# A decoder layer in one launch: places of its steps per group of heads, a second queue at the start, FFN pieces held back at the end

## The chip, the cores and the metric

The kernel runs on 1 core of one Trainium2 chip. The time is the device time of one launch in microseconds. The engines are TensorE (PE, matrix products), VectorE (DVE), ScalarE (ACT), GpSimd (POOL) and SyncE (SP, which here only starts transfers). Each engine takes its instructions strictly in the order in which they were written; engines wait for each other on semaphores.

## What is computed

A pre-norm decoder layer for a batch of 8, 512 tokens, width 512, 16 heads of 32, with a feed forward of 1536:

```python
x = x + _L0_attn_ref(_layernorm(x), Wv, bv, Wo, bo)        # q = k = v = x @ Wv.T + bv; softmax; @ Wo.T + bo
x = x + _L0_xattn_ref(ctx, _layernorm(x), b, seq_len)      # keys, values = halves of ctx; no projections
x = x + _L0_ffn_ref(_layernorm(x), w_gate, w_up, w_down)   # silu(x @ gate.T) * (x @ up.T) @ down.T, int weights
```

Cross-attention adds a bias `b` per key and masks keys at or past `seq_len`. All softmax scores are 512 x 512 per head.

## The kernel before, in words

**Planner.** `layout()` builds one list of steps, and every engine walks this same list and emits its part of each step (`walk(do)`). So the place of a step in the list fixes its order on every engine. The list is cut in slots. A batch has a period of 168 slots: 64 for self-attention (`SA`, 4 groups of 4 heads, 16 slots each: 4 key tiles by 4 heads), 40 in the middle (`MID`), 64 for cross-attention (`CA`). `sa_slot`, `mid_slot` and `ca_slot` turn a place within a batch into a slot. Inside a slot the order is: the row maximum (`maxima`), the exponential (`probs`), the `AFTER` steps, the `OTHER` steps, and FFN pieces.

**Attention.** Each unit is done twice. `maxima`: TensorE writes scores to `score_a` (L723), VectorE takes their negated row maximum (L1062, `negmax`). `shift` and `shift_row` turn the maxima of a group into a row of `q_stack`. `probs`: TensorE writes the transposed, shifted scores to `score_b` (L739), ScalarE takes the exponential (L919). Both score tiles have two buffers: a product waits for the reader of the one two before. The maxima run ahead of the exponentials by `LEAD` slots (22 or 30). `values` multiplies by the values. Row sums are made by GpSimd over key tiles (`sum_first`, `sum_third`, `sum_last`, two adds each, L1173, L1197, L1190 or L1187) and closed by `denom` on TensorE (L771). With `SUMS` "p" GpSimd makes all three pairs of adds into `acc`; with "n" it makes two, and `denom` runs over `acc` and `probs[:, 3]`. `sum_first` of a group waits for the `denom` before it.

In self-attention `divide` (VectorE: four reciprocals L1077, then a product), `fold`, `fold_lo`, `out_proj`, `out_add` and LN2 (`stats`, `rstd`, `scale`, `norm`, `norm_lo`) follow for the group's token tile; then `queries` fills `q_stack` by transfer. In cross-attention `den_copy`, `back_d`, `back_r`, `back_o` and `back_add` add the result to `res`. LN3 follows after the last group, early in the self-attention of the next batch: `stats` waits for the last `back_add` (L1207, GpSimd), `scale` writes `xn`, which has two buffers.

**Feed forward.** The FFN of batch b is cut in 64 pieces (`ffn_pieces`): per half of the tokens 24 gate/up pieces of 8 products and 8 down pieces of 6. `layout` lays them greedily into the slots of batch b + 1 from slot `FIRST_FFN` = 27 on: each slot adds `LEVEL` to `room` (kept within `ROOM` = 400 either way) and takes off the weights of the steps already there; a piece is put when

```python
if ((room >= weight // 2 or slot >= sa_slot(B, FIRST_FFN))
        and (not begins or max(held[slot], held[slot + 1]) < BANKS)):
```

Weights are TensorE's time in units (200 for a gate/up piece, 300 for a down piece, 50 for one score product). `work` has three PSUM banks (`BANKS`), taken by `claim` and given back by the releasing step; a gate/up bank is released by `silu` on VectorE.

**Start.** `first` is the list before slot 0: LN1 of batch 0, the projection, `stack_proj` (copies into `k_stack` and `q_stack` by transfers of SP), `tables` (small rows for the mask, and the low part of Wo), `add_bo`. TensorE waits before anything for `row99_in`, a transfer into row 99 of `k_stack`. The raw `wv` and `wo` are split in a high part by ScalarE (`weight_hi`, L844) and a low part by VectorE (`weight_lo`, L978).

## Time and profile before

| | us |
|---|---|
| median of 3 runs | 1873.61 (1871.11 to 1877.1) |
| profiled execution | 1870.67 |
| its span, first to last instruction | 1868.9 |
| mean granted TensorE clock | 0.961 of full |

The span is what the views divide up. Times in them are microseconds from its start; a window's row gives its start and end, its length, for PE, PEld (weight loads), DVE, ACT and POOL the busy time and, in brackets, the instructions, then the granted clock of TensorE, the share of time for which the transfer engines were busy and their rate. In a timeline the bracket at the end gives how long the engine was idle before the instruction and what released it.

### The profile page before, as it was taken

To read this page: it belongs to the slowest core of one execution; us is meant where nothing else is said; L and a number is where in the kernel's file an instruction comes from. 1 tells how busy PE (TensorE), PEld (TensorE's weight loads), DVE (VectorE), ACT (ScalarE), POOL (GpSimd) and SP (SyncE) were. 2 spreads that over 40 slices of the span, in tenths; PEclk is the share of its full clock that TensorE was granted. 3 is DMA by queue.
4 is the path that set the end of the run, shared out by engine and by line. 5 is a ranking of instruction groups with operands and counts; after the bars stand their busy time and mean duration, and the time that the engine had idled before them with its cause. 6 is when DMAs were issued, how large, how long until landed. Compare 5 with 4: busy or idle time off the path is not lost.

```text
span 1868.9 us, 34476 instructions
## 1 busy us (share of the span) xinstructions
PE 1660.9 (89%) x13248; PEld 897.1 (48%) x13248; DVE 1221.1 (65%) x2203; ACT 984.2 (53%) x1903; POOL 1115.1 (60%) x793
## 2 busy tenths in 40 slices
PE   3876989899898998989988998989989899889879
PEld 2232335454464545654455544645456544555356
DVE  3766667775677657675677756776576865767233
ACT  2473666445663556635564456635566355644532
POOL 1372678546693577816785465935778167854732
PEclk9786999999999999999999999999999999999989
DMA  4743142103411044112421034110341113110000
GB/s 134 159 134 91 20 103 64 43 15 58 117 26 48 7 77 111 38 29 34 98 61 48 15 56 113 31 48 8 72 108 46 29 31 79 53 51 16 12 2 23
DMA packets 109398, 107.85 MB, mean 58 GB/s; under 512 B 38297, under 2 KB 87833, under 8 KB 108209
## 3 DMA queue, kind: packets, MB, share of 16 engines
q1 hardware_dynamic: 107186, 105.37, 23.2%
q8 instruction: 106, 1.74, 0.4%
q10 hardware_dynamic: 2048, 0.27, 0.1%
q14 instruction: 58, 0.48, 0.1%
HBM read 46.58 MB, written 8.41 MB: 29 GB/s over the span
## 4 chain that ended last, share of the span: by engine, by line
PE 59%; DVE 16%; POOL 9%; issue 8%; ACT 5%; DMA 1%; SPq 1%; ACTq 1%; DVEq 0%; POOLq 0%
PE work L816 12%; PE score_a L723 8%; PE score_b L739 8%; DVE negmax L1062 7%; PE attn L751 6%; PE work L834 5%; PE work L696 4%; PE work L771 4%; PE attn L757 3%; PE work L799 3%; PE work L684 3%; DVE work L1077 2%; POOL acc L1190 2%; ACT probs L919 2%; POOL acc L1173 2%
## 5 line engine op out<-in xcount | busy, mean ns | idle before, releaser
L1062 DVE TENSOR_REDUCE negmax<-score_a 128x1 f32<-128x512 f32 x1024 | 672.9, 683 | 321.3 <-PE score_a L723 317.0
L919 ACT ACTIVATE probs<-score_b 128x512 f32<-128x512 f32 x1024 | 593.8, 597 | 470.3 <-PE score_b L739 459.8
L723 PE MATMUL score_a<-k_stack,q_stack 99*128 99x512 f16 (+1 forms) x1024 | 404.8, 403 | 74.0 <-DVE negmax L1062 55.5
L739 PE MATMUL score_b<-q_stack,k_stack 100*128 100x512 f16 (+1 forms) x1024 | 398.7, 393 | 28.0 <-ACT probs L919 21.1
L1173 POOL TENSOR_TENSOR acc<-probs 128x1024 f32<-128x1024 f32 x128 | 299.8, 2364 | 144.6 <-PE work L771 124.9
L1213 POOL TENSOR_TENSOR hid<-hraw,hid 128x256 f16<-128x256 f32 x192 | 128.5, 676 | 249.4 <-ACT hid L965 249.4
L723 PEld LDWEIGHTS score_a<-k_stack,q_stack 99*128 99x128 f16 (+1 forms) x1024 | 101.1, 99 | 270.2 <-DVE negmax L1062 182.4
L816 PE MATMUL work<-x3T,wg 128*128 128x256 f16 x1536 | 200.6, 274 | 28.5 <-DVE hraw L1122 19.7
L1197 POOL TENSOR_TENSOR acc<-acc,probs 128x1024 f32<-128x1024 f32 x96 | 224.8, 2360 | 0.0
L1190 POOL TENSOR_TENSOR acc<-acc,probs 128x1024 f32<-128x1024 f32 x96 | 224.6, 2364 | 0.0
L816 PE MATMUL work<-x3T,wu 128*128 128x256 f16 x1536 | 200.0, 273 | 0.0
L816 PEld LDWEIGHTS work<-x3T,wg 128*128 128x128 f16 x1536 | 147.4, 98 | 80.2 <-DVE hraw L1122 28.9
L834 PE MATMUL work<-wd,hid 128*128 128x512 f16 x768 | 184.4, 379 | 0.0
L816 PEld LDWEIGHTS work<-x3T,wu 128*128 128x128 f16 x1536 | 150.1, 98 | 43.8
L1118 DVE SCALAR_TENSOR_TENSOR th<-th,work 128x256 f32<-128x256 f32 x192 | 80.3, 418 | 132.7 <-ACT th L960 132.1
L739 PEld LDWEIGHTS score_b<-q_stack,k_stack 100*128 100x128 f16 (+1 forms) x1024 | 101.5, 99 | 127.1 <-ACT probs L919 58.8
L1151 POOL TENSOR_TENSOR rs<-mv,powers 128x1 f32<-128x1 f32 (+2 forms) x56 | 37.4, 669 | 191.2 <-DVE mv L1031 190.3
L757 PEld LDWEIGHTS attn<-probs,v_self 128*32 128x32 f32 x4096 | 118.5, 139 | 30.4 <-issue 26.5
L757 PE MATMUL attn<-probs,v_self 128*32 128x128 f32 x4096 | 130.3, 281 | 0.0
L874 ACT ACTIVATE xn<-res,off,rs 128x512 f32<-128x512 f32 x64 | 68.9, 1078 | 111.6 <-POOL off L1159 110.3
L751 PE MATMUL attn<-probs,v_ctx 128*32 128x512 f32 x1024 | 124.0, 602 | 0.0
L1077 DVE RECIPROCAL work<-work 128x128 f32<-128x128 f32 x128 | 118.5, 943 | 1.7 <-PE work L771 1.7
(82 smaller groups left out, 1779.5 us busy)
## 6 DMA issues: line engine op xcount, KB each, us to landing
k_stack<-pqT SPq DMA_DIRECT2D x192, 128.0 KB
q_stack<-pqT SPq DMA_DIRECT2D x96, 128.0 KB
xin<-in_x SPq DMA_DIRECT2D x32, 256.0 KB, 7.3
res<-in_x SPq DMA_DIRECT2D x8, 1024.0 KB, 5.3
v_ctx<-in_ctx SPq DMA_DIRECT2D x8, 1024.0 KB, 6.1
keyT<-in_ctx_kT SPq DMA_DIRECT2D x32, 256.0 KB, 3.4
out<-res SPq DMA_DIRECT2D x32, 256.0 KB, 2.0
q_stack<-actT SPq DMA_DIRECT2D x96, 64.0 KB
```

What stands on the lines that cost most here:

```text
L723: nc.tensor.matmul(score_a[:, n % 2, :], q_stack[0:K_MAX[x_], g, j, P * t:P * (t + 1)], k_stack[0:K_MAX[x_], g, j, :], start=True, stop=Tr ...
L739: nc.tensor.matmul(score_b[:, n % 2, :], k_stack[0:rows, g, j, P * kt:P * (kt + 1)], q_stack[0:rows, g, j, :], start=True, stop=True).then ...
L751: last = nc.tensor.matmul(attn[DH * j:DH * (j + 1), :], head_values(x_, kt, g, j), probs[:, kt, j, :], start=kt == 0, stop=kt == T - 1)
L757: last = nc.tensor.matmul(attn[DH * i:DH * (i + 1), P * j:P * (j + 1)], head_values(x_, kt, g, j), probs[:, kt, j, P * i:P * (i + 1)], sta ...
L816: last = nc.tensor.matmul(bank_of(key)[:, HALF * half:HALF * (half + 1)], wt[:, k, P * m:P * (m + 1)], x3T[:, a, k, HALF * hf:HALF * (hf + ...
L834: last = nc.tensor.matmul(bank_of(key), hid[:, a, m, P * tt:P * (tt + 1)], wd[:, m, :], start=m == 0 and a == 0, stop=m == MH - 1 and a == 1)
L919: nc.scalar.activation(probs[:, kt, j, :], score_b[:, n % 2, :], ACT.Exp, scale=(1.0 / (SP_ * SP_ * DH ** 0.5), 1.0 / CA_SCORE)[x_]).then_ ...
L1062: nc.vector.tensor_reduce(negmax[:, g % 2, T * j + t:T * j + t + 1], score_a[:, n % 2, :], AX_X, ALU.max, negate=True).then_inc(max_done, 1)
L1077: nc.vector.reciprocal(part, part).then_inc(inverted, 1)
L1173: nc.gpsimd.tensor_tensor(acc[:, j:j + 2], probs[:, 0, j:j + 2], probs[:, 1, j:j + 2], ALU.add).then_inc(sums, 1)
L1190: nc.gpsimd.tensor_tensor(acc[:, j:j + 2], acc[:, j:j + 2], probs[:, 3, j:j + 2], ALU.add).then_inc(sums, 1)
L1197: nc.gpsimd.tensor_tensor(acc[:, j:j + 2], acc[:, j:j + 2], probs[:, 2, j:j + 2], ALU.add).then_inc(third_added, 1)
```

## The change

It does four things.

1. Each place of a step becomes a tuple with one entry per group of heads (and for sums, per kind of attention). `LEVEL` becomes nine levels, one for each group of 16 slots and one for the middle. `SUMS` of the last cross-attention group goes from "n" to "p". `SILU`, `TANH`, `HIDDEN` go from 1, 1, 3 slots after their piece to 1, 0, 2.
2. LN3 statistics have a place each, `STATS3`: in slots of the next self-attention 15, 16, 17 and 20, before 15, 16, 17 and 18; scales and transposes likewise.
3. At the start, the constant rows 96 of `k_stack` are loaded at once, the wait for row 99 moves to the first cross-attention product, `weight_v` and `weight_o` move forward, ScalarE's queue issues the first `q_stack` transfers, and `add_bo` of batch 0 moves from `first` into its self-attention.
4. The last 19 pieces (`HOLD`) of the FFN of batch 6 wait for slot `sa_slot(B, HOLD_AT)`, 4 slots before the end of the last cross-attention; from `sa_slot(B, 0)` on a piece needs no room.

```diff
-OUT_AT = 33
-DENOM_MID = 23
-FOLD = 6
+DENOM = {SA: (24, 24, 24, 23), CA: (25, 23, 24, 24)}
+DIVIDE = (24, 27, 25, 23)
+DIVIDE_STEP = (1, 0, 0, 1)
+FOLD = (29, 31, 27, 28)
+OUT_AT = (32, 33, 30, 31)
+OUT_ADD = (37, 37, 36, 33)
+STATS2 = (39, 37, 37, 35)
+SCALE2 = (41, 40, 39, 38)
+NORM2 = (45, 42, 40, 40)
+BACK = (29, 30, 28, 27)
+EVAC = (17, 17, 17, 18)
+SUM_FIRST = {SA: (10, 8, 8, 8), CA: (8, 8, 9, 7)}
+THIRD = {SA: (12, 13, 11, 10), CA: (10, 12, 13, 12)}
+SUM_LAST = {SA: (19, 16, 17, 15), CA: (16, 16, 15, 19)}
+LOAD_X = 25
+ADD_BO = (27, 30, 31, 35)
+KEYS_AT = (7, 15, 25, 33)
+STATS1 = (47, 50, 50, 51)
+RSTD1 = 55
+SCALE1 = (59, 61, 65, 66)
+PROJ_AT = (13, 17, 21, 25)
+NORM1 = (5, 7, 11, 14)
+STATS3 = (79, 80, 81, 84)
+SCALE3 = (83, 84, 86, 86)
+NORM3 = (86, 86, 88, 88)
-LEVEL = 285
-LEVEL_MID = 210
+LEVELS = (240, 310, 285, 300, 210, 290, 275, 225, 220)
-TANH, SILU, HIDDEN = 1, 1, 3
+TANH, SILU, HIDDEN = 0, 1, 2
+HOLD, HOLD_AT = 19, -4
-SUMS = {SA: "nppp", CA: "pppn"}
+SUMS = {SA: "nppp", CA: "pppp"}
...
+def level(n):
+    if n < PHASE:
+        return LEVELS[n // UNITS]
+    return LEVELS[G] if n < PHASE + MID else LEVELS[G + 1 + (n - PHASE - MID) // UNITS]
...
+            if b == B - 2 and n_piece == len(pieces) - HOLD:
+                slot = max(slot, sa_slot(B, HOLD_AT))
...
-                room += LEVEL_MID if PHASE <= slot % PERIOD < PHASE + MID else LEVEL
+                room += level(slot % PERIOD)
...
-                if ((room >= weight // 2 or slot >= sa_slot(B, FIRST_FFN))
+                if ((room >= weight // 2 or slot >= sa_slot(B, 0))
...
     first = [("stats", 1, 0, t) for t in range(T)] + [("rstd", 1, 0, (0, 1, 2, 3))]
-    first += [("scale", 1, 0, 0), ("scale", 1, 0, 1), ("norm", 1, 0, 0), ("norm", 1, 0, 1), ("norm_lo", 1, 0, 0),
-              ("scale", 1, 0, 2), ("norm_lo", 1, 0, 1), ("scale", 1, 0, 3), ("norm", 1, 0, 2), ("norm", 1, 0, 3),
-              ("norm_lo", 1, 0, 2), ("norm_lo", 1, 0, 3), ("weight_v",)]
+    first += [("weight_v",), ("scale", 1, 0, 0), ("scale", 1, 0, 1), ("norm", 1, 0, 0), ("scale", 1, 0, 2),
+              ("norm", 1, 0, 1), ("norm_lo", 1, 0, 0), ("scale", 1, 0, 3), ("norm", 1, 0, 2), ("norm_lo", 1, 0, 1)]
     for t in range(T):
         first += [("proj", 0, t, k) for k in range(KD)] + [("proj_add", 0, t)]
-        if t:
+        if t == 0:
+            first += [("norm_lo", 1, 0, 2), ("norm", 1, 0, 3), ("norm_lo", 1, 0, 3)]
+        else:
             first += [("proj_t", 0, t - 1), ("proj_lo", 0, t - 1)]
+        if t == 1:
+            first += [("weight_o",)]
...
+        def fill_stack(eng, stack, src, parts, done, g, tokens=slice(0, S)):
+            for r, part in enumerate(parts):
+                eng.dma_start(stack[DH * r:DH * (r + 1), g, :, tokens], src[:, part, g, tokens]
+                             ).then_inc(done, 16)
...
             load_ordered(0)
+            for g in range(G):
+                sp.dma_start(k_stack[96:97, g], row_consts[0:1, 0:HG * S].rearrange("r (j s) -> r j s", j=HG)
+                             ).then_inc(stack_sa[g], 16)
...
-            pe.wait_ge(row99_in, 16)
...
+                            if b == 0 and g == 0:
+                                pe.wait_ge(row99_in, 16)
...
+                elif kind == "stack_proj" and step[1] == 0:
+                    _, b, g = step
+                    wait_released(act, ("proj_t", b, T - 1))
+                    fill_stack(act, q_stack, pqT, Q_PARTS, stack_sa[g], g)
...
+                    if b:
+                        sp.dma_start(k_stack[96:97, g], row_consts[0:1, 0:HG * S].rearrange("r (j s) -> r j s", j=HG)
+                                     ).then_inc(stack_sa[g], 16)
+                    fill_stack(sp, k_stack, pqT, K_PARTS, stack_sa[g], g)
+                    if b:
+                        fill_stack(sp, q_stack, pqT, Q_PARTS, stack_sa[g], g)
...
-                if kind == "tables":
+                if kind == "weight_o":
                     weight_hi(1, wo_raw, wo)
```

## Rows read from the trace of the kernel before

**Rows 1.** The page: busy time, share and instructions of each engine.

```profile
PE 1660.9 (89%) x13248; PEld 897.1 (48%) x13248; DVE 1221.1 (65%) x2203; ACT 984.2 (53%) x1903; POOL 1115.1 (60%) x793
```

**Rows 2.** Windows of batch 3: stretch, length, busy time (instructions) of PE, PEld, DVE, ACT, POOL.

```profile
695.70:712.50 16.80, 15.70 (x138) 6.57 (x137) 11.00 (x19) 11.10 (x22) 11.79 (x6) 1.00 0.82 189
712.50:740.00 27.50, 22.48 (x233) 14.11 (x234) 21.47 (x41) 19.13 (x36) 20.47 (x15) 0.88 0.26 74
...
761.40:781.60 20.20, 19.82 (x244) 13.81 (x242) 15.00 (x31) 13.97 (x28) 16.72 (x15) 1.00 0.14 35
781.60:829.60 48.00, 40.24 (x297) 22.87 (x296) 36.05 (x68) 13.99 (x29) 15.84 (x18) 1.00 0.19 49
829.60:851.90 22.30, 21.62 (x148) 12.93 (x146) 15.95 (x29) 13.98 (x30) 13.34 (x10) 1.00 0.01 2
851.90:875.30 23.40, 23.23 (x137) 10.61 (x136) 15.22 (x26) 12.43 (x24) 13.40 (x7) 1.00 0.00 0
875.30:895.40 20.10, 19.90 (x131) 9.78 (x130) 9.28 (x17) 11.78 (x25) 15.29 (x10) 1.00 0.54 81
895.40:914.80 19.40, 18.74 (x106) 7.29 (x105) 11.29 (x19) 9.41 (x18) 12.20 (x6) 1.00 0.28 69
```

**Rows 3.** The chain that ended last, its end: start, length, instructions.

```profile
1824.00 10.36 PE work L834 x48
1834.36 20.96 PE work L816 x192
```

**Rows 4.** Timeline of the first 52 us: start, length, instruction; idle before it, releaser.

```profile
10.15 1.91 ACT L844 ACTIVATE wv<-probs 128x2048 f16<-128x2048 f32 x1 [8.14 <-DMA probs<-in_wvT]
...
12.19 1.52 ACT L874 ACTIVATE xin<-xin,off,rs 128x512 f32<-128x512 f32 x2
...
18.39 1.94 PE L684 MATMUL work<-ident,xin 128*128 128x128 f32 x8 [18.39 <-DMA k_stack<-in_row_consts]
...
24.96 2.28 DVE L978 SCALAR_TENSOR_TENSOR wv<-probs,wv 128x2048 f16<-128x2048 f32 x1
...
27.34 6.63 PE L696 MATMUL work<-wv,actT 128*128 128x512 f16 x24 [3.66 <-issue]
...
45.21 1.89 SPq L594 DMA_DIRECT2D q_stack<-pqT  x3
...
50.64 1.03 PE L723 MATMUL score_a<-k_stack,q_stack 96*128 96x512 f16 x2 [9.11 <-DMA q_stack<-pqT]
```

**Rows 5.** Windows of the last batch, columns of rows 2.

```profile
1702.50:1723.50 21.00, 20.82 (x155) 13.54 (x153) 14.76 (x29) 12.96 (x29) 12.01 (x9) 1.00 0.01 2
...
1744.70:1759.90 15.20, 13.12 (x80) 4.73 (x78) 2.64 (x5) 9.58 (x19) 12.58 (x7) 1.00 0.05 18
...
1778.40:1801.10 22.70, 10.21 (x57) 5.16 (x58) 6.78 (x18) 6.42 (x11) 8.98 (x8) 0.78 0.00 0
```

**Rows 6.** Groups on the page: busy time, mean ns of one, idle before.

```profile
L1197 POOL TENSOR_TENSOR acc<-acc,probs 128x1024 f32<-128x1024 f32 x96 | 224.8, 2360 | 0.0
...
L1077 DVE RECIPROCAL work<-work 128x128 f32<-128x128 f32 x128 | 118.5, 943 | 1.7 <-PE work L771 1.7
```

**Rows 7.** Timeline of TensorE, a denominator on two tiles.

```profile
703.67 1.06 PE L771 MATMUL work<-acc,ones 128*32 128x512 f32 x8
704.53 1.07 PE L771 MATMUL work<-probs,ones 128*32 128x512 f32 x8
```

**Rows 8.** Waits in self-attention group 1: total, times, longest.

```profile
PE score_a L723 <- DVE negmax L1062: 3.6, 4, 1.1
...
PE work L816 <- DVE hraw L1122: 1.4, 1, 1.4
```

**Rows 9.** Timeline of self-attention group 1, VectorE.

```profile
714.78 0.69 DVE L1021 BATCH_NORM_STATS2 bst<-res 128x6 f32<-128x512 f32 x1 [1.41 <-POOL res L1207]
```

**Rows 10.** Window of the low clock, columns of rows 2.

```profile
719.50:726.30 6.80, 5.71 (x20) 3.61 (x20) 5.04 (x12) 5.78 (x11) 5.51 (x4) 0.50 0.57 173
```

**Rows 11.** Waits in the middle of batch 3.

```profile
PE work L684 <- ACT xn L874: 3.0, 2, 1.6
```

More of the change, by code:

```diff
@@ L181, in layout @@
-                last = x == SA and g == G - 1
-                d = at + (DENOM_MID if last else UNITS + HG + HG - 1 + LAG)
-                put(d, AFTER, ("denom", b, x, g))
+                put(at + EVAC[g], AFTER, ("evacuate", b, x, g))
+                put(at + SUM_FIRST[x][g], OTHER, ("sum_first", b, x, g, 0), ("sum_first", b, x, g, 2))
+                if SUMS[x][g] == "p":
+                    for j in (0, 2):
+                        put(at + THIRD[x][g] + j, OTHER, ("sum_third", b, x, g, j))
@@ new lines, in layout @@
+                    put(at + STATS2[g], OTHER, ("stats", 2, b, g), ("rstd", 2, b, (g,)))
+                    put(at + SCALE2[g], OTHER, ("scale", 2, b, g))
+                    put(at + NORM2[g], OTHER, ("norm", 2, b, g))
+                    put(at + NORM2[g] + 1, OTHER, ("norm_lo", 2, b, g))
+                else:
+                    put(at + DENOM[x][g] + 1, AFTER, ("den_copy", b, x, g))
+                    put(at + BACK[g], OTHER, ("back_d", b, g))
+                    put(at + BACK[g] + 1, OTHER, ("back_r", b, g), ("back_o", b, g))
+                    put(at + BACK[g] + 2, OTHER, ("back_add", b, g))
@@ L206, in layout @@
             put(sa_slot(b, LOAD_X), OTHER, ("load_x", b))
-            for t in range(T):
-                put(sa_slot(b, ADD_BO[t]), OTHER, ("add_bo", b, t))
+        for t in range(T):
+            put(sa_slot(b, ADD_BO[t]), OTHER, ("add_bo", b, t))
         if b + 1 < B:
```

101 lines of the change are left out of this document (29 added, 72 removed).

## Prediction

> **What bounds the kernel now.** I read the page first: TensorE is busy for 89% of the span and no other engine for more than 65% [rows 1]. The trace repeats: I cut it where every 16th `score_b` matmul starts (a group of heads is 16 slots), and from batch 1 to 6 each batch takes about 218.6 us (219.1 the one shown). The windows of one batch [rows 2] are, in order, self-attention groups 0, 1 and 3 (group 2, left out, is like 3: 20.2 busy of 21.4), the middle with the tail of group 3, and cross-attention groups 0 to 3. The reader is to see three kinds of stretch. Cross-attention (85.2 us) has TensorE busy for 83.5: there TensorE's work is the time. Self-attention group 0 has 15.7 busy of 16.8, but it is thin work: two matmuls of 0.22 us (48 in 10.36 [rows 3]) in slots of about 0.65 us, so ScalarE (11.1) and GpSimd (11.8) set its pace. Group 1 (22.5 of 27.5) and the middle (40.2 of 48.0) have real holes. So a batch holds 202 us of TensorE work as shown and some 17 us of idle, and what can be won is the idle, plus thin stretches filled with work from full ones.
>
> Then the ends. The first 50 us [rows 4] hold no score. After the last exponentials comes a tail in which TensorE waits for row sums and LN3 and then does the last feed forward (FFN) alone [rows 5].
>
> **Start.** Now the first transpose is released at 18.4 by the transfer into row 99 of `k_stack`, though its LN1 tile is ready near 13; the projection waits further, for `weight_lo`, which VectorE does after the last `norm_lo` (25.0 to 27.2), and starts at 27.3 [rows 4]. The change moves the row-99 wait to the first cross-attention and `weight_v` ahead of the scales. Four constant transfers now stand before `wv` on SP's queue, about 0.4 us each, so `wv` lands at some 11.7 instead of 10.15; 1.9 us to convert, two scales of 0.8 us, and the first transpose is at about 14.7. `weight_lo` ends near 16, if the small constants have landed (bounds: at once, or as late as row 99 at 18.4, since they are issued before it). Projection start: 17 to 21, I take 18.8, 8.5 us earlier. Behind it one transpose group and `weight_o` (1.9 and 2.3 us, in holes of those engines) now lie between the projections: 1.5 us back. The stacks: SP issues three K and three Q transfers in series, 0.65 us each [rows 4]; ScalarE now issues the Q ones beside them, which saves some 2 us. `tables`, nine small VectorE operations, still ends before the stacks land. Sum: -8.5 + 1.5 - 2 = -9 (bounds -5 and -12). The leading maxima behind it are as before. The Trainium skill (DMA: Bandwidth & Descriptors, Issuing engines are not separate DMA queues) says that issuing from several engines saves only the time to issue: by it too the second queue is worth the 1.9 us of the three Q issues and nothing in transfer; no run here shows more yet.
>
> **Each batch, A: the level of the plan.** A gate/up piece is 8 matmuls of the 192 that took 20.96 us, so 0.87 us; a down piece 6 of 48 in 10.36, 1.30 us [rows 3]. The plan gives them 200 and 300, so one unit is 4.35 ns. The old level of 285 puts the last piece of batch b at slot 159 (cross-attention group 3). I walked the new levels from slot 136: cross-attention group 2 gets about 900 units instead of 2000, group 3 600 instead of 1200, the next batch's self-attention group 0 1200 instead of none, and the eighth and last of the second half's down pieces falls at about slot 17 of the next batch. So 4.8 and 2.6 us leave full stretches (20.1 and 19.4 us now) and 5.2 us enter thin ones. In group 2 another floor is near: 6 GpSimd adds of 2.36 us are 14.2 us [rows 6], one `back_add` comes on top, and batch 7, which has almost no FFN there, takes 15.2 [rows 5]. I put groups 2 and 3 at 16 and 17, the next group 0 at 18: 51 instead of 56.3, so -5.3 (bounds: 0, if GpSimd's chain takes it all, and -8).
>
> **B: `SUMS` of the last cross-attention group, n to p.** TensorE has 8 matmul records fewer in that denominator: -0.9 us (703.67 to 704.53 for as many [rows 7]). GpSimd has two adds more, 4.7 us. In groups 2 and 3 it then has 12 adds and two `back_add`, some 31 us, for 33: hidden if it never waits, up to +4.7 if it does. I take -0.9 and let the half below cover the rest.
>
> **C: self-attention group 1.** Now VectorE waits 1.4 us for the last `back_add` [rows 9], then does four LN3 statistics among maxima; TensorE has four waits for `negmax`, 3.6 us in all [rows 8], and behind them the granted clock falls to 0.50, 1.2 GHz, for 6.8 us [rows 10]. It does so once in each of seven batches. The new places bring denominator and `back_*` 1 to 2 slots forward and the fourth statistic two slots back, and two down pieces fall at about slots 15 and 17, just where TensorE starved. The divides of group 0 start at slot 24, beside a denominator and values in which VectorE now idles, so `silu` should free a bank in time for the piece that waits 1.4 us [rows 8]. ScalarE's busy time in this window is 19.1 us and VectorE's 21.5 of 27.5 [rows 2], so not more than 6 can go; two of the three waits, -3 (bounds 0 and -6). The lower clock is costed at nothing extra, as ScalarE is busy 5.8 of the 6.8 us [rows 10]: it would set the pace at either clock. The Trainium skill (TensorE: Matmul & The Clock Gate, Terms) prices such time at half its length, which is 3.4 us a batch; that belongs to a rival below.
>
> **D: middle and the other groups.** The scale and transpose of the last LN2 tile come two slots later after its statistics instead of one, out-projection 3 two slots earlier: TensorE's two waits for `xn`, 3.0 us in all [rows 11], can shrink. The four divides of groups 1 and 2 now stand in one slot, four reciprocals of 0.94 us [rows 6] and a product in one piece; no maxima are due there, but `silu` and `fold` queue behind it, the fold of group 2 only two slots later. Cover: ScalarE is busy 14.0 of 20.2 us. I take -2 (bounds +3 and -5). The rest (keys, `load_x` at 25 with stores some 8 us before it, LN1 places) lies in slack: 0.
>
> Sum A to D: -11.2 a batch. These are best places on engines in strict order, and two of them push GpSimd and VectorE towards their own floors; I take half, -5.6, seven times: -39.
>
> **Tail.** 19 pieces (11 x 0.87 + 8 x 1.30 = 20 us) of batch 6 move from the cross-attention of batch 7 to slot 164 and after. Its groups 0 and 1 (21.0 us for the first [rows 5], as much for the second) then run like group 2, 15.2 or a little more each: about 31.3, so -10.7. At the end TensorE has 22.7 us from the last score to the first gate piece with 12.5 idle [rows 5], which the held pieces fill, but they also stand in order before the denominator (some 3 us late), between it and `back_d` (3.9 us for 3 pieces less 0.6 for the copy), and ahead of the statistics through two `down_add`: +7. Sum -4 (bounds -9 and +3).
>
> **Total.** -9 - 39 - 4 = -52 on the profiled 1870.7, so 1819. The median of the runs is 1873.6, 2.9 higher (0.16%); the prediction is for a median, 1821. I write 1820.
>
> **Rivals.**
> Full gain: the places do what they can. A to D whole give 7 x 11.2 = 78, with the ends 91: 1783. For it: [rows 8 to 10] show one cause with seven repeats, and with TensorE kept busy the clock need not fall; if TensorE were the bound there, 6.8 us at half speed are 3.4 us of work a batch, 24 in all, most of the difference to my sum. Against: ScalarE's 5.8 us of 6.8. Chance 0.17.
> Only the ends: the period is set by amounts of work on VectorE, ScalarE and GpSimd, not by places; a wait moved is a wait. Then -13, 1861. For it: VectorE is busy 21.5 of 27.5 us in group 1 and 36 of 48 in the middle [rows 2]. Chance 0.17 for 1842 to 1868.
> Slower: GpSimd's chain. The last cross-attention denominator needs first, third and last sums, 14.2 us after the previous denominator, with a `back_add` between. If A to D give nothing and the two added adds are whole on the path, it is 7 x (4.7 - 0.9) = +27, less 13: 1887. It decides when a batch loses over 2.7 us. For it: no GpSimd slack beyond 2 us in B. Against: between those two denominators I count 3775 units, 16.4 us. Chance 0.08.
>
> **Numbers.** Forecast (1800 to 1842) 0.55; full gain 0.17; ends 0.17; slower 0.08; within 0.3% 0.03. A difference under about 0.3%, 5.6 us, can't be told from none. Faster 0.89, same 0.03, slower 0.08. The range takes most of both neighbours: 1785 to 1858.
>
> **What would show it.** First `score_a` at 41 to 42 instead of 50.6. A batch of 213 us (207 in the full case); cross-attention groups 2 and 3 at 16 and 17; `down` matmuls in the next group 0. Group 1 at 24 to 26 without four `negmax` waits, the fall of the clock gone or not. No wait of TensorE for a GpSimd sum in steady state. In the tail, matmuls of batch 6 between the last `score_b` and the last denominator. I would be wrong above all if TensorE waits for GpSimd at the last denominator of each batch, or if `fold` behind the joined divides stops ScalarE.

## Result: 1754.9 us, 118.5 us less than before

The changed kernel takes 1754.88 us (median of 4, 1753.89 to 1755.91) against 1873.4 us for the kernel before beside it (median of 4, 1871.11 to 1877.1). The ratio is 0.9368, with a 95% interval of 0.9353 to 0.9383. The profiled span went from 1868.9 to 1752.5 us and the mean granted clock from 0.961 to 0.976. The forecast of 1820 was 65 us too high, and the measured time is 30 us below its range.

**Profile after.** The row of engines on the page, against [rows 1]:

```profile
PE 1622.2 (93%) x13184; PEld 873.8 (50%) x13184; DVE 1217.8 (69%) x2203; ACT 989.4 (56%) x1903; POOL 1150.0 (66%) x809
```

TensorE has 64 matmuls less (eight denominators, B) and 39 us less busy time; GpSimd has 16 adds more.

The windows of batch 3, cut as in [rows 2] where every 16th `score_b` starts: self-attention groups 0 to 3, the middle with the tail of group 3, cross-attention groups 0 to 3 (columns of [rows 2]; last the granted clock, the DMA share and GB/s):

```profile
652.00:669.50 17.50, 17.37 (x149) 7.73 (x148) 11.34 (x19) 10.44 (x21) 14.44 (x8) 1.00 0.82 196
669.50:693.80 24.30, 22.48 (x246) 13.47 (x245) 23.56 (x42) 18.30 (x35) 18.66 (x15) 1.00 0.31 94
693.80:713.90 20.10, 19.32 (x227) 12.07 (x226) 15.97 (x31) 14.78 (x29) 19.77 (x16) 1.00 0.13 35
713.90:735.30 21.40, 21.19 (x249) 14.24 (x248) 14.37 (x32) 15.69 (x32) 20.55 (x17) 1.00 0.13 34
735.30:778.00 42.70, 39.20 (x299) 23.27 (x297) 34.12 (x65) 12.15 (x25) 12.64 (x17) 1.00 0.21 54
778.00:798.70 20.70, 20.70 (x148) 13.37 (x147) 16.75 (x32) 14.70 (x32) 13.00 (x11) 1.00 0.01 1
798.70:822.10 23.40, 23.23 (x138) 10.58 (x136) 14.78 (x25) 12.38 (x23) 14.02 (x7) 1.00 0.00 1
822.10:839.20 17.10, 16.35 (x112) 7.78 (x111) 8.36 (x16) 11.86 (x25) 14.52 (x9) 1.00 0.59 94
839.20:856.00 16.80, 16.45 (x95) 5.97 (x94) 11.78 (x21) 10.15 (x20) 15.99 (x9) 1.00 0.22 50
```

In the same order the lengths before were 16.8, 27.5, 21.4, 20.2, 48.0, 22.3, 23.4, 20.1 and 19.4 us. The batch went from 219.1 to 204.0 us: the middle gave 5.3, self-attention group 1 3.2, cross-attention groups 2 and 3 5.6, group 0 1.6, self-attention group 2 1.3; groups 0 and 3 of self-attention took back 0.7 and 1.2. Idle time of TensorE fell from 17 to 7.7 us a batch. The clock column reads 1.00 in group 1, where it read 0.88 (of batches 1 to 7 only batch 1 still has a spell of low clock there, 0.93 over the group). TensorE's busy time in group 1 is 22.48 us before and after, though two down pieces have come in.

The timeline of the start, against [rows 4] (start, length, instruction; idle before it, releaser):

```profile
10.73 1.91 ACT L861 ACTIVATE wv<-probs 128x2048 f16<-128x2048 f32 x1 [8.72 <-DMA probs<-in_wvT]
13.39 2.29 DVE L999 SCALAR_TENSOR_TENSOR wv<-probs,wv 128x2048 f16<-128x2048 f32 x1 [2.44 <-DMA lens_i<-in_lens]
13.49 1.94 PE L699 MATMUL work<-ident,xin 128*128 128x128 f32 x8 [13.49 <-ACT xin L895]
16.87 3.62 PE L711 MATMUL work<-wv,actT 128*128 128x512 f16 x12
...
40.64 1.04 PE L740 MATMUL score_a<-k_stack,q_stack 96*128 96x512 f16 x2 [8.84 <-DMA q_stack<-pqT]
```

The first scores come at 40.64 instead of 50.64, the first transpose at 13.49 instead of 18.39.

The last batch, against [rows 5]: cross-attention groups 0 and 2, and the time from the last `score_b` to the first gate piece of the last feed forward:

```profile
1594.90:1608.50 13.60, 12.56 (x67) 4.82 (x65) 11.00 (x20) 9.52 (x20) 8.66 (x7) 1.00 0.00 0
1623.60:1641.50 17.90, 13.13 (x67) 3.50 (x66) 2.51 (x5) 10.12 (x20) 15.72 (x8) 0.81 0.00 1
1656.90:1684.50 27.60, 24.26 (x166) 14.27 (x164) 11.13 (x29) 10.13 (x21) 15.30 (x16) 1.00 0.06 20
```

Its chain that ended last shows the held pieces (L833 gate/up, L851 down) around the denominator (L788) and the steps behind it:

```profile
1660.51 6.22 PE work L833 x56
1666.73 1.03 PE work L788 x8
1667.76 4.06 PE work L851 x18
1671.81 0.44 PE work L796 x4
1672.25 1.29 PE work L851 x6
1673.54 0.44 PE work L804 x4
1673.98 5.19 PE work L851 x24
1679.17 0.02 issue
1679.20 0.69 DVE res L1151
```

The 116.4 us of span, cut at the first `score_b` of self-attention in batches 0, 1 and 7 and of cross-attention in batch 7: 9.7 us before the first, 5.4 in the rest of batch 0, 86.1 in batches 1 to 6 (14.4 each), 6.4 in batch 7 to the end of its middle, 8.8 from there to the end.

### The profile page after: what moved, and what is told of

Read it like the earlier page. It is cut to its first block, busy times and chain, and to the rows that moved or that the text cites. A ratio compares the mean times of both kernels' runs of the same rounds, so it can differ in the third digit from the quotient of the medians.

```text
span 1752.5 us, 34367 instructions
## 1 busy us (share of the span) xinstructions
PE 1622.2 (93%) x13184; PEld 873.8 (50%) x13184; DVE 1217.8 (69%) x2203; ACT 989.4 (56%) x1903; POOL 1150.0 (66%) x809
## 4 chain that ended last, share of the span: by engine, by line
PE 71%; DVE 13%; issue 6%; POOL 4%; ACT 3%; DMA 2%; ACTq 0%; SPq 0%; POOLq 0%; DVEq 0%
PE work L833 17%; PE score_a L740 11%; PE score_b L756 9%; PE work L851 7%; PE attn L768 6%; DVE negmax L1084 6%; PE attn L774 5%; PE work L816 4%; PE work L711 4%; PE work L788 4%; DVE work L1099 2%; ACT probs L940 2%; PE work L699 2%; POOL acc L1212 1%; DVE actT L1060 1%
## 5 line engine op out<-in xcount | busy, mean ns | idle before, releaser
L940 ACT ACTIVATE probs<-score_b 128x512 f32<-128x512 f32 x1024 | 585.2, 597 | 318.6 <-PE score_b L756 297.1
L740 PE MATMUL score_a<-k_stack,q_stack 99*128 99x512 f16 (+1 forms) x1024 | 396.7, 395 | 64.8 <-DVE negmax L1084 47.3
L756 PE MATMUL score_b<-q_stack,k_stack 100*128 100x512 f16 (+1 forms) x1024 | 391.6, 386 | 26.7 <-ACT probs L940 22.9
L1219 POOL TENSOR_TENSOR acc<-acc,probs 128x1024 f32<-128x1024 f32 x112 | 263.0, 2361 | 0.0
L1212 POOL TENSOR_TENSOR acc<-acc,probs 128x1024 f32<-128x1024 f32 x112 | 261.6, 2359 | 0.0
L833 PE MATMUL work<-x3T,wg 128*128 128x256 f16 x1536 | 200.2, 273 | 4.3 <-DVE actT L1060 4.3
L833 PE MATMUL work<-x3T,wu 128*128 128x256 f16 x1536 | 199.5, 273 | 0.0
L851 PE MATMUL work<-wd,hid 128*128 128x512 f16 x768 | 183.6, 379 | 0.0
L833 PEld LDWEIGHTS work<-x3T,wg 128*128 128x128 f16 x1536 | 148.5, 98 | 55.4 <-DVE actT L1060 10.5
L833 PEld LDWEIGHTS work<-x3T,wu 128*128 128x128 f16 x1536 | 149.4, 98 | 39.6 <-issue 2.1
L774 PEld LDWEIGHTS attn<-probs,v_self 128*32 128x32 f32 x4096 | 112.7, 138 | 24.6 <-issue 18.4
```

The costliest lines, as they stand in the source:

```text
L740: nc.tensor.matmul(score_a[:, n % 2, :], q_stack[0:K_MAX[x_], g, j, P * t:P * (t + 1)], k_stack[0:K_MAX[x_], g, j, :], start=True, stop=Tr ...
L756: nc.tensor.matmul(score_b[:, n % 2, :], k_stack[0:rows, g, j, P * kt:P * (kt + 1)], q_stack[0:rows, g, j, :], start=True, stop=True).then ...
L774: last = nc.tensor.matmul(attn[DH * i:DH * (i + 1), P * j:P * (j + 1)], head_values(x_, kt, g, j), probs[:, kt, j, P * i:P * (i + 1)], sta ...
L833: last = nc.tensor.matmul(bank_of(key)[:, HALF * half:HALF * (half + 1)], wt[:, k, P * m:P * (m + 1)], x3T[:, a, k, HALF * hf:HALF * (hf + ...
L851: last = nc.tensor.matmul(bank_of(key), hid[:, a, m, P * tt:P * (tt + 1)], wd[:, m, :], start=m == 0 and a == 0, stop=m == MH - 1 and a == 1)
L940: nc.scalar.activation(probs[:, kt, j, :], score_b[:, n % 2, :], ACT.Exp, scale=(1.0 / (SP_ * SP_ * DH ** 0.5), 1.0 / CA_SCORE)[x_]).then_ ...
```

## Experiments

Each kernel is the changed one with the edit shown, unless it says otherwise, and was timed beside the kernel before. A time behind a plus or minus is against the changed kernel's 1754.9 us, except where another is named. Stretches are start to start as in the windows above. I use "hole" for idle time of TensorE.

**e1: the old levels where cross-attention's groups 2 and 3 had lost pieces.**

```diff
-LEVELS = (240, 310, 285, 300, 210, 290, 275, 225, 220)
+LEVELS = (240, 310, 285, 300, 210, 290, 275, 285, 285)
```

> The changed kernel with the levels of cross-attention groups 2 and 3 back at 285: FFN units there go from 1100 and 600 back to 2000 and 1200, the last piece from slot 188 to 163, none in the next self-attention group 0 and two pieces fewer in group 1. Theory 'levels' (moving pieces into thin stretches is worth what step A said, whole): cross-attention groups 2 and 3 go from 17.1 and 16.8 us to about 20 and 19, group 0 from 17.5 to about 16, so about 5 us a batch for six batches, 1785 to 1790 us. If the two down pieces are also what cured group 1, its four waits and the low clock return and it is 3 us a batch more, about 1805. Rival 'places' (the places of steps did it, the pieces only moved idle time): less than 1.5 us a batch, 1755 to 1765.

Measured: 1788.14 us, ratio 0.9545 (0.9530 to 0.9559): +33. Cross-attention groups 2 and 3 take 20.2 and 18.6 us and self-attention group 0 takes 17.1, where the changed kernel has 17.1, 16.8 and 17.5. Group 1, two pieces lighter, takes 23.5 us where the clock stays up, so the level is worth 3.7 us in such a batch (207.7 against 204.0). But in group 1 of batches 1, 2, 5 and 6 the clock now falls to 0.50 for 3.4 us, and the same plan takes 25.0 us there. Group 0 is hardly shorter without its pieces, since TensorE now waits there, also for GpSimd's last sum. The waits of TensorE in group 0 of batch 4 (total, times, longest):

```profile
PE score_a L740 <- DVE negmax L1084: 1.1, 2, 0.6
PE work L788 <- POOL acc L1212: 1.0, 1, 1.0
```

**e2: TANH, SILU and HIDDEN as before; e11 and e12: one half of that each; e15: HIDDEN earlier still.**

```diff
-TANH, SILU, HIDDEN = 0, 1, 2
+TANH, SILU, HIDDEN = 1, 1, 3      (e2)
+TANH, SILU, HIDDEN = 1, 1, 2      (e11)
+TANH, SILU, HIDDEN = 0, 1, 3      (e12)
+TANH, SILU, HIDDEN = 0, 1, 1      (e15)
```

> The changed kernel with tanh, silu and hidden back at 1, 1 and 3 slots behind their piece instead of 0, 1 and 2; same plan of FFN pieces. The prediction gave this edit no term. Theory 'banks' (an FFN bank was released late, and TensorE waited for it in the middle and in cross-attention group 0, where the gain of 5.3 and 1.7 us a batch was larger than forecast): the middle goes from 42.7 to about 46, cross-attention group 0 from 20.6 to 22, a wait of gate/up for hraw returns; 4 to 5 us a batch, 1780 to 1790. Rival 'slack': silu was never late once the divides moved; within 0.5 us a batch, 1753 to 1758.

> The changed kernel with tanh alone one slot later (1, 1, 2): tanh then stands in silu's slot, behind the exponential of that slot on ScalarE. Theory 'tanh': VectorE comes to silu before tanh is done and holds the maxima behind it and the bank; nearly all of the 28 us, 1775 to 1783. Rival 'hidden': nearly nothing, 1755 to 1760.

> The changed kernel with hidden alone one slot later (0, 1, 3): the copy on ScalarE and the subtraction on GpSimd stand one slot further back; silu two pieces on waits for the buffer of hraw. Theory 'tanh': nearly nothing, 1755 to 1760. Rival 'hidden': GpSimd frees hraw late, silu waits, nearly all of the 28 us, 1775 to 1783.

> The changed kernel with hidden one slot behind its piece, so in silu's slot (0, 1, 1). If hidden pays by freeing hraw and GpSimd early, it may pay once more, 2 to 8 us, 1747 to 1753. Rival: ScalarE then waits for silu in front of the next exponential, and the loss is larger, 1760 to 1775.

Measured: e2 1782.91 us (0.9515, 0.9501 to 0.9529), +28; e11 1770.21 (0.9449, 0.9431 to 0.9467), +15.3; e12 1768.22 (0.9437, 0.9419 to 0.9454), +13.3; e15 1761.28 (0.9400, 0.9386 to 0.9414), +6.4. The two halves add up: 28.6 for 28. The place was not where I looked: the middle stays at 42.7 us in e2, and what grows is self-attention group 3 (21.4 to 23.0), cross-attention group 0 (by 0.8) and group 3 (by 1.0). Of e11 and e12 both theories were half right, as each slot costs about the same. In self-attention group 3 a gate piece (L833) gets its bank late: VectorE's `norm_lo` into `actT` (L1060), which frees it, comes later. The wait in the changed kernel, then in e11:

```profile
PE work L833 <- DVE actT L1060: 0.2, 1, 0.2
```

```profile
PE work L833 <- DVE actT L1060: 1.6, 1, 1.6
```

e12 loses in cross-attention group 3, where TensorE now waits for GpSimd at the denominator of group 2 and the changed kernel has no such wait (e15 loses there too, 0.5 us a batch):

```profile
PE work L788 <- POOL acc L1212: 1.1, 1, 1.1
```

**e3: the old places of LN3; e5: these, and the last cross-attention denominator and its way back late; e10: e5 and the levels of e1.**

```diff
-STATS3 = (79, 80, 81, 84)
-SCALE3 = (83, 84, 86, 86)
-NORM3 = (86, 86, 88, 88)
+STATS3 = (79, 80, 81, 82)
+SCALE3 = (83, 84, 85, 86)
+NORM3 = (85, 86, 87, 88)
...
-DENOM = {SA: (24, 24, 24, 23), CA: (25, 23, 24, 24)}      (e5, e10)
-BACK = (29, 30, 28, 27)
+DENOM = {SA: (24, 24, 24, 23), CA: (25, 23, 24, 25)}
+BACK = (29, 30, 28, 29)
```

> The changed kernel with LN3 statistics, scales and transposes back at their old places (slots 15 to 18, 19 to 22, 21 to 24 of the next self-attention). Theory 'places' (the fourth statistic in slot 18 crowds VectorE): waits for negmax of 3 us or more come back in group 1, the clock may fall again, +2 to +3 us a batch, 1770 to 1776. Rival 'earlier back_add and down pieces' (VectorE no longer waits for GpSimd's last add and TensorE has other work there): under 0.7 us a batch, 1754 to 1760, clock at 1.00 in group 1.

> The changed kernel with the LN3 places back and also the last cross-attention denominator at place 25 and its back steps at 29, one and two slots later, as before. The LN3 places alone were worth 0.25 us a batch in the steady windows. Theory 'back_add' (group 1 was cured because the last back_add comes before the first statistic, so that VectorE does not stand still in front of queued maxima): VectorE waits for GpSimd's res again in every batch, 1.5 to 2.5 us more in self-attention groups 0 and 1, 1772 to 1780 us. Rival 'pieces' (down pieces in slots 15 and 17 and in group 0 fill the hole): under 0.7 us a batch against the run with the LN3 places back, 1760 to 1766.

> As the run before in this call, and the levels of cross-attention groups 2 and 3 back at 285, so no down pieces in self-attention group 0 nor before slot 27: all that could have cured group 1 is undone but the earlier divides. Theory 'any one of them is enough' (each of the three alone kept the hole closed): waits for negmax of 3 us and the low clock return in each batch, more than the sum of the single losses (33 for the levels, 8 for LN3), 1805 to 1815. Rival 'additive': 1788 + 8 + the loss of the late back_add, 1795 to 1803. Rival 'divides': group 1 stays at 24 to 25 us, 1788 to 1792.

Measured: e3 1763.1 us (0.9402, 0.9382 to 0.9422), +8; e5 1775.38 (0.9487, 0.9465 to 0.9509), +20.5; e10 1797.99 (0.9598, 0.9584 to 0.9612), +43. LN3's own places are worth some 0.2 us in a steady batch; 3.6 of e3's 8 us lie before batch 1, and 1.7 in batch 3, where the clock falls once in group 1 (26.2 us at 0.93, 24.5 at 1.00 in batch 4). With the earlier way back of the last group `back_add` is ready in time. In e5 VectorE waits for it again, as in [rows 9], which the changed kernel no longer shows:

```profile
676.94 0.69 DVE L1043 BATCH_NORM_STATS2 bst<-res 128x6 f32<-128x512 f32 x1 [1.38 <-POOL res L1229]
```

TensorE's waits for `negmax` in group 1 did not come back with it: 1.7 us in three, as in the changed kernel, where [rows 8] has 3.6. More of e5's loss is in group 0 than in group 1 (windows of both, batch 3; 17.5 and 24.3 in the changed kernel):

```profile
656.30:675.80 19.50, 18.83 (x154) 8.64 (x153) 11.66 (x19) 11.63 (x23) 13.55 (x8) 1.00 0.73 176
675.80:700.60 24.80, 21.35 (x240) 12.94 (x239) 21.41 (x41) 17.25 (x33) 19.09 (x14) 1.00 0.29 93
```

And that loss is not of the way back alone. The denominator moved by a slot takes room from the plan there, so one down piece goes from group 1 to group 0: e5 has four in group 0 and one in group 1, the changed kernel three and two. The fourth of group 0, just before group 1 begins at 675.80:

```profile
674.29 1.46 PE L851 MATMUL work<-wd,hid 128*128 128x512 f16 x6
```

By e17 below such a move costs group 0 about 1.1 us, half of the 2.0.

In e10 group 1 takes 25.9 to 26.9 us in batches 2 to 7 and the clock falls there again in each of them (0.93 over that of batch 3); its waits for `negmax` are 3.8 us:

```profile
682.30:708.20 25.90, 21.61 (x233) 13.40 (x234) 21.89 (x42) 18.43 (x35) 19.28 (x14) 0.93 0.26 78
```

e10 costs 43 us, and e1 and e5 cost 53.5 us when each is done alone: the two edits share 10. With the old levels no piece stands in group 0 or early in group 1, so e10 has none to move, which is about 1.1 us a batch of that.

**e4: `SUMS` of the last cross-attention group n again.**

```diff
-SUM_LAST = {SA: (19, 16, 17, 15), CA: (16, 16, 15, 19)}
-SUMS = {SA: "nppp", CA: "pppp"}
+SUM_LAST = {SA: (19, 16, 17, 15), CA: (16, 16, 15, 18)}
+SUMS = {SA: "nppp", CA: "pppn"}
```

> The changed kernel with the sums of the last cross-attention group back at n (GpSimd makes two adds less, 4.7 us, TensorE eight matmul records more, 0.9 us, and the last key tile of probs is held until the denominator). Theory 'TensorE's work': +0.9 us a batch, 1760 to 1763. Rival 'GpSimd's chain': its adds were on the path of the last denominator, and taking two away helps or is neutral, 1745 to 1756. Second rival 'buffer': holding probs delays the exponentials of the next group 0 behind the denominator, which is now later, +2 us a batch or more, 1768 or more.

Measured: 1764.33 us (0.9416, 0.9402 to 0.9430), +9.5. The window of self-attention group 0, which holds that denominator, is 0.9 us longer, with the eight matmuls; GpSimd's two adds less change nothing. The steady batches hold under half of the 9.5; the rest lies in the first and the last batch, where spells of low clock fall differently. Self-attention group 1 of batch 0, which the edit doesn't touch, takes 19.9 us at a clock of 0.91 in e4 and 18.3 at 1.00 in the changed kernel. A few microseconds of every difference here can be of that kind.

```profile
655.00:673.40 18.40, 18.27 (x157) 8.03 (x156) 11.31 (x19) 10.54 (x20) 12.19 (x7) 1.00 0.78 186
```

**e6: self-attention groups 1 to 3, places from the denominator to LN2 as before.**

```diff
-DENOM = {SA: (24, 24, 24, 23), CA: (25, 23, 24, 24)}
-DIVIDE = (24, 27, 25, 23)
-DIVIDE_STEP = (1, 0, 0, 1)
-FOLD = (29, 31, 27, 28)
-OUT_AT = (32, 33, 30, 31)
-OUT_ADD = (37, 37, 36, 33)
-STATS2 = (39, 37, 37, 35)
-SCALE2 = (41, 40, 39, 38)
+DENOM = {SA: (24, 25, 25, 23), CA: (25, 23, 24, 24)}
+DIVIDE = (24, 26, 26, 24)
+DIVIDE_STEP = (1, 1, 1, 1)
+FOLD = (29, 31, 31, 30)
+OUT_AT = (32, 33, 33, 33)
+OUT_ADD = (37, 37, 35, 35)
+STATS2 = (39, 39, 37, 37)
+SCALE2 = (41, 41, 39, 39)
```

> The changed kernel with denominator, divides, fold, out-projection, out_add, statistics, scale and transpose of LN2 of self-attention groups 1, 2 and 3 back at their places of before (the plan moves 600 units of out-projection from group 3 back to the middle, FFN pieces fill the rest). The middle lost 5.3 us a batch where 2 was forecast, and tanh, silu and hidden had no share in it. Theory 'chain' (out-projection 2 and 3 earlier, divides together, so the bank of the denominator and the LN2 chain of tile 3 come early): the middle goes back to 47 to 48 us and group 3 to 20.5, 4 to 5 us a batch for eight batches, 1785 to 1795. Rival 'start of the middle' (the middle is shorter only because more of its out-projection stands in group 3, so nothing is gained in the sum of both): under 1 us a batch, 1755 to 1762.

Measured: 1778.09 us (0.9497, 0.9481 to 0.9513), +23. The middle takes 46.4 us, 3.7 more, and groups 2 and 3 are 0.3 and 0.4 us shorter: 3.0 us net. (In the plan 600 units of out-projection go to the middle and two gate pieces come out of it.) TensorE's waits for `xn` in the middle are back, first e6, then the changed kernel; [rows 11] has 3.0 us for them:

```profile
PE work L699 <- ACT xn L895: 3.3, 2, 1.7
```

```profile
PE work L699 <- ACT xn L895: 0.8, 1, 0.8
```

**e7 and e8: the kernel before, with one edit of the change alone.**

```diff
-LEVEL = 285      (e7, against the kernel before)
-LEVEL_MID = 210
+LEVELS = (285, 285, 285, 285, 210, 285, 285, 225, 220)
...
-TANH, SILU, HIDDEN = 1, 1, 3      (e8, against the kernel before)
+TANH, SILU, HIDDEN = 0, 1, 2
```

> The kernel before with one edit: the levels of cross-attention groups 2 and 3 are 225 and 220 instead of 285 (FFN units there 1400 and 600 instead of 2000 and 1200, 1200 in the next self-attention group 0, last piece at slot 175 instead of 159). Undone in the changed kernel this cost 33 us. Theory 'levels stand alone': -3.5 to -5 us a batch for six batches, 1843 to 1853. Rival 'levels need the rest' (the pieces go where VectorE and GpSimd are late with the old places, and group 1 still has its hole and its low clock): under 1.5 us a batch, 1864 to 1872.

> The kernel before with one edit: tanh, silu and hidden at 0, 1 and 2 slots behind their piece instead of 1, 1 and 3. Undone in the changed kernel it cost 28 us. Theory 'stands alone': TensorE's two waits for hraw in a batch (1.4 and 1.6 us) go, and self-attention group 3 and cross-attention groups 0 and 3 lose 1 us each: -4 us a batch, 1842 to 1850. Rival 'needs the rest': the waits are set by the divides in front of silu on VectorE: -1 us a batch or less, 1864 to 1872.

Measured: e7 1878.97 us (1.0025, 1.0013 to 1.0037), 5.5 slower than the 1873.5 of before, with the interval wholly above 1. e8 1864.02 us (0.9954, 0.9940 to 0.9967), 9.5 less. So what costs 33 us to take out gives nothing when it is put in first, and 28 us become 9.5. TensorE's wait of 1.4 us for `hraw` in group 1 [rows 8] is still there in e8, and not there in e2. In batches 2 and 6 of e8 the spell of low clock in group 1 is 3.4 us long, in the others 6.8. Groups 0 and 1 together, batches 2 and 3:

```profile
477.80:521.50 43.70, 37.17 (x372) 19.98 (x372) 32.53 (x60) 29.00 (x56) 32.08 (x21) 0.96 0.48 119
694.60:738.70 44.10, 38.38 (x372) 20.71 (x371) 32.54 (x60) 29.09 (x56) 32.38 (x21) 0.92 0.47 118
```

The windows of e7 show where the level's gain goes; self-attention groups 0 and 1, then cross-attention groups 2 and 3:

```profile
695.30:715.60 20.30, 19.63 (x162) 8.87 (x161) 11.63 (x20) 11.01 (x21) 11.79 (x6) 1.00 0.72 169
715.60:742.70 27.10, 21.74 (x235) 13.46 (x234) 21.73 (x41) 19.24 (x36) 20.33 (x15) 0.94 0.25 75
877.60:896.80 19.20, 18.05 (x118) 8.45 (x117) 9.11 (x17) 11.84 (x25) 13.95 (x9) 1.00 0.56 85
896.80:914.40 17.60, 16.64 (x94) 6.08 (x93) 10.46 (x18) 9.40 (x18) 13.44 (x7) 1.00 0.23 61
```

Cross-attention gives 2.7 us against [rows 2], and group 0 takes 3.5 for four down pieces of 1.30 us. Its idle was only 1.1 us before, so there was no hole for them.

**e9: the ends only.** All places, levels and sums of a batch as before; what is left of the change is the start, the held pieces and the code. **e16** adds the places and sums of cross-attention to e9 (and the first sum of self-attention group 0 at slot 10), **e14** the two lower levels to e16, **e18** other levels of groups 0 and 1 to e14.

```diff
-LEVELS = (285, 285, 285, 285, 210, 285, 285, 285, 285)      (e16)
+LEVELS = (285, 285, 285, 285, 210, 285, 285, 225, 220)      (e14)
+LEVELS = (230, 310, 285, 285, 210, 285, 285, 225, 220)      (e18)
```

> The changed kernel with every place, level and sum of the middle batches back: its plan from batch 1 to 6 is step for step that of the kernel before; new are only the start and the held pieces. Theory 'ends add': the start is worth 9.7 us as in the trace of the changed kernel, the held pieces 4 to 9, so 1855 to 1861. Rival: the held pieces gain nothing where the last batch keeps its old places (only the start, 1863 to 1865).

> The same without the levels (285 for all cross-attention groups). Theory 'levels need the cross-attention places' and the other way round: the places alone gain what the sums and the earlier back step gave, 2 to 3 us a batch, 1843 to 1850, and the difference to the run with levels is 25 us or more. Rival 'places do it all': as fast as with the levels, within 5 us.

> The run that has only the ends changed (1863.7), and to it the levels 225 and 220 for cross-attention groups 2 and 3 and all new places of cross-attention (sums p, denominators, back, sums); self-attention, LN3, tanh, silu and hidden as before. Theory 'levels need the cross-attention places': the gain of step A comes whole, 5 us a batch, plus 0.9 for the sums and 2 for the back step: 1810 to 1825. Rival 'levels need the rest too' (tanh and hidden, self-attention chain): under half of it, 1840 to 1855.

> The run with the ends, the cross-attention places and the levels 225 and 220 (1831.8), its five pieces in group 0 spread as three in group 0 and two in group 1 (levels 230 and 310 there). Theory 'hole': group 0 from 20.4 to 17.5 to 18, group 1 stays: 2.5 us a batch, 1815 to 1819. Rival 'LN3 first': with the old LN3 places group 1 has no room for two more pieces before VectorE is free, group 1 gets 1.5 us longer, 1823 to 1829.

Measured: e9 1863.68 us (0.9948, 0.9932 to 0.9965); e16 1839.35 (0.9813, 0.9796 to 0.9829); e14 1831.81 (0.9775, 0.9760 to 0.9789); e18 1818.18 (0.9709, 0.9692 to 0.9725).

The ends alone are worth 10 us by the ratio (6 to 13 by its interval) and 5.8 between the profiled spans, less than the 10.6 by which the first probabilities come earlier: 4.3 go in batch 0, whose self-attention group 2 takes 26.5 us instead of 20.8 (its window in e9):

```profile
89.80:116.30 26.50, 19.16 (x180) 9.50 (x178) 13.68 (x23) 14.27 (x24) 19.25 (x13) 0.82 0.41 115
```

At the end the held pieces only change place in e9: 8.2 us less in the last cross-attention, 9.0 more after it. So whatever the held pieces give in the changed kernel, they give only with new places. The places and sums of cross-attention give 24 us (e16): the waits for `negmax` in self-attention group 1 go from 3.6 us to 2.4, and group 1 takes 24.3 to 26.2 us in batches 2 to 7 instead of 27.0 to 27.7; behind them the levels give 7.5 (e14), and another 13.6 (e18) when only three of the pieces fall in group 0 and two in group 1's hole. Windows of self-attention groups 0 and 1 in e14, then e18:

```profile
677.60:698.00 20.40, 20.14 (x161) 8.99 (x160) 12.46 (x21) 11.24 (x22) 15.58 (x9) 1.00 0.69 168
698.00:723.30 25.30, 21.36 (x234) 13.34 (x234) 21.35 (x41) 18.41 (x35) 19.00 (x14) 0.93 0.27 91
```

```profile
675.00:693.40 18.40, 17.97 (x149) 7.78 (x149) 12.08 (x21) 10.97 (x22) 15.53 (x9) 1.00 0.78 187
693.40:718.50 25.10, 22.32 (x246) 13.55 (x245) 21.77 (x41) 18.48 (x35) 19.10 (x15) 1.00 0.29 91
```

**e13: cross-attention's denominators of groups 1 and 2, their way back and all its sums at the old places; e17: all five pieces in group 0.**

```diff
+DENOM = {..., CA: (25, 25, 25, 24)}      (e13)
+BACK = (29, 29, 29, 27)
+SUM_FIRST = {..., CA: (8, 8, 8, 8)}
+THIRD = {..., CA: (12, 12, 12, 12)}
+SUM_LAST = {..., CA: (16, 16, 16, 19)}
...
-LEVELS = (240, 310, 285, 300, 210, 290, 275, 225, 220)      (e17)
+LEVELS = (285, 310, 285, 300, 210, 290, 275, 225, 220)
```

> The changed kernel with the denominators, back steps and sums of cross-attention groups 0 to 2 at the places of before (denominators at 25, back at 29, sums at 8, 12 and 16); the last group keeps its places, levels stay. Theory 'GpSimd chain' (a group emptied of pieces runs at the pace of sums, denominator, next sums, and the new places shorten it): cross-attention group 2 goes from 17.1 to about 19 us as in the kernel before with the levels alone, 2 to 3 us a batch, 1770 to 1780. Rival 'last group only' (it is the last group's early back step alone): within 0.7 us a batch, 1755 to 1760.

> The changed kernel with the level of self-attention group 0 at 285 instead of 240: five down pieces there (1500 units) and none before slot 27 of group 1, instead of three and two. Theory 'hole': group 0 holds about 2.5 us of hole for pieces (TensorE waits 1.0 for GpSimd at the last denominator and for negmax when no piece stands there), the slots beyond it charge each piece 0.9 us and more of its 1.30; group 1's hole takes two pieces for nothing. So group 0 goes from 17.5 to 20 us, group 1 stays near 24.5: 2 to 2.5 us a batch, 1767 to 1772. Rival 'anywhere thin': within 0.5 us a batch, 1753 to 1758.

Measured: e13 1781.05 us (0.9505, 0.9491 to 0.9519), +26: group 0 takes 19.5 us, group 1 25.3 at a clock of 0.93, cross-attention groups 2 and 3 0.6 and 0.5 more. The time is near the forecast of its theory, but the place is not: group 2 was to take 19 us and takes 17.7. Here too the plan moved, by the same one down piece from group 1 to group 0, so e13 does not show what the sums and denominators alone are worth.

e17 1771.25 (0.9466, 0.9440 to 0.9492), +16.4: group 0 takes 19.7 us without any idle, and group 1 24.0 or 25.6 with 3.3 idle. Two pieces moved from group 1 to group 0 lengthen that by 2.2 us, close to 1.1 for each piece of 1.30. Group 1 without them takes 24.0 us at full clock, only 0.3 less than with them, and 25.6 in the batches with a spell of low clock (3, 5 and 6), though its waits for `negmax` are 3.1 us either way. Groups 1 of batches 3 and 4:

```profile
672.60:698.20 25.60, 22.34 (x235) 12.26 (x234) 23.32 (x42) 18.49 (x35) 18.79 (x15) 0.93 0.30 90
880.00:904.00 24.00, 20.74 (x235) 12.12 (x234) 23.35 (x42) 18.67 (x35) 18.83 (x15) 1.00 0.31 95
```

No run takes the held pieces alone out of the changed kernel.

## Why the prediction was wrong

**The step that failed is the halving:** "These are best places on engines in strict order, and two of them push GpSimd and VectorE towards their own floors; I take half, -5.6, seven times: -39". A batch gave 14.4 us, more than the full sum of 11.2. Had the sum been left whole, the total would have been 1783; measured is 28 less. The second step that failed is the one that put `TANH`, `SILU`, `HIDDEN` at nothing. Term by term:

- **Start, -9: right.** It gave 9.7 to the first probabilities. `weight_lo` waited 2.44 us for the small constants, within the bounds named, and the projection began at 16.87, just before the range of 17 to 21. Batch 0 gave 5.4 us more, which had no term; e9 shows that the earlier start alone loses part of its gain in batch 0.
- **A, 51 us for three stretches: right in size, by another way.** They take 17.1, 16.8 and 17.5, together 51.4. The walk was a piece off: five down pieces leave cross-attention, three for group 0 (900 units, not 1200) and two for group 1, and they do so in six batches, not seven. And I let 5.2 us of pieces enter a "thin" stretch for 1.2, and thin is not empty: group 0's slots had little idle, and each piece of 1.30 us costs it about 0.9 us (e7: four for 3.5) to 1.1 (e17), until there is a hole. In the changed kernel group 0 has a hole (e1 without the pieces: 2.6 us idle, 1.0 of it for GpSimd), which comes with cross-attention's places and sums (e16: 2.5 idle, where 1.1 was before), and two of the five pieces fall in group 1's. For the batch as before, A is worth nothing (e7); with cross-attention's places 7.5 us (e14); in the full change 33 (e1).
- **B, -0.9: right** (0.9 in e4's steady batches), with GpSimd's adds hidden, as the count of 16.4 us between the denominators had said.
- **C, -3: right in size (27.5 to 24.3), in part by luck.** TensorE's idle time there fell from 5.0 to 1.8 us while two pieces of 1.30 came in. Its waits for `negmax` went from 3.6 us [rows 8] to 1.7 in three. The pieces did most of that, as the step had hoped: the waits stay at 1.7 in e5, with one piece in group 1, and are 3.2 and 3.1 in e1 and e17, with none. The late fourth statistic is worth 0.2 a batch (e3). The wait for `hraw`, 1.4 us, is still there in e8, e9, e14, e16 and e18 and gone in e2 and e6. The places of self-attention group 0 are new in these two and old in the other five. That fits the step's early divides of group 0, but no run moves them alone.
- **The low clock, "costed at nothing extra": missed.** Under e8 and e17 stand two windows of one plan each, which differ by 3.4 us of half clock. In e17, and in e1, TensorE has no idle time in the spell, and it costs 1.6 and 1.5 us; in e8, as in the kernel before, it has some, and 3.4 us cost 0.4 to 0.9. So the 6.8 us of [rows 10] cost some 1 to 2 us, my estimate from e8; no run has the old plan without a spell. The Trainium skill (TensorE: Matmul & The Clock Gate, Terms) prices such a spell at half its length, 1.7 us for 3.4. The trace agrees with that in e1 and e17 and shows half of it or less in e8. The sum had no term for the clock, and none for what the two pieces cost; in C the two hid each other.
- **D, -2: mis-sized.** Middle and groups 2 and 3 gave 5.4 us net in batch 3. Places of the chain are 3.0 of them (e6), by the waits for `xn`, as the step said.
- **No term at all: `TANH`, `SILU`, `HIDDEN`.** One slot earlier for each of two of the three steps is worth 28 us when undone last (e2), 15 and 13 (e11, e12), 4 us a batch, and 9.5 when done first (e8). The prediction has no word on them beyond "The rest [...] lies in slack: 0". What they cure are late banks: a gate piece's wait for `norm_lo` in group 3 (e11) and a denominator's for GpSimd (e12). Undone last they are 28 of the 65 us between the forecast's 1820 and the measured time.
- **Tail, -4: mis-sized, inside its bounds.** It gave 8.8: 13.9 in the last cross-attention, 5.1 back behind it, where I had 10.7 and 7. Its idle after the last score fell from 12.5 to 3.3 us.

**The rivals.** "Full gain" came nearest and was still 28 us too high; its argument on the low clock is borne out where TensorE has no idle time in the spell (e1, e17), and holds by half or less in group 1 as it was (e8). "Only the ends" is answered by e9: the ends give 10, and places are worth the other 108. "Slower" named a mechanism that exists: TensorE waits 1.0 us for GpSimd at the last denominator in e1, and 1.1 at the one before it in e12. It waits at neither in the changed kernel, where feed-forward matmuls stand ahead of the last one, and e4 shows the two added adds at nothing.

Undone one at a time, the parts cost 33, 28, 23, 20.5 and 9.5 us (e1, e2, e6, e5, e4) and the ends alone give 10: 124 in all for 118.5. That the sum is so near hides that the parts are not independent, and that e5's 20.5 hold a moved piece and every part a few microseconds of clock in the first and last batch: done first, levels give -5.5 and not 33, and `TANH` and `HIDDEN` 9.5 and not 28. What stays open is where the 5.4 us of batch 0 come from, and how much of the tail's gain is due to the held pieces.

## What to carry to other kernels

Give every changed constant a term or a reason in the trace, and above all one that moves a step which frees a buffer: the one edit that I left out was worth 28 us when taken out last. Don't halve a sum for general doubt when each term already has bounds; keep the doubt in the range. Price a spell of low clock by two batches of one run that differ in nothing else, not by how busy another engine is. Where a planner fills slots by weight, compare its plans before an edit is read as one edit: a denominator moved by one slot also moved a down piece. Work moved to a stretch where TensorE is thin costs most of its length there unless the trace shows idle time in that slot, so an edit of amounts has to be tried both first and last: its worth here went from -5.5 to +33 us with what stood beside it.
